# Stores of 128 partitions issued as two halves of 64, with a wait between the halves

**Profile.** The page is one execution under the profiler, slowest core; times in us unless marked ns, Lnnn a source line. Parts: engine busy times, 40 slices in busy tenths (PEclk is TensorE's granted clock), DMA queues, the critical chain, the costliest instruction groups (busy, mean ns, idle before and its releaser), DMA issues.

```text
span 1335.8 us, 4072 instructions
## 1 busy us (share of the span) xinstructions
PE 376.9 (28%) x1552; PEld 297.5 (22%) x1552; DVE 1119.6 (84%) x256; ACT 79.3 (6%) x133; POOL 0.7 (0%) x6
## 2 busy tenths in 40 slices
PE   6333223222323232223232222223231223232300
PEld 4222222211222221222222222222221222222200
DVE  7999989777998987698989768989977689989890
ACT  2000000000000000000000000000000000000000
POOL 0000000000000000000000000000000000000000
PEclk9555555555555555555555555555555555555555
DMA  9999999999999999999999999999999999999997
GB/s 393 435 428 437 431 434 430 428 427 432 434 430 437 429 426 430 430 427 439 434 428 428 424 429 436 430 434 430 435 417 427 436 435 428 438 428 435 427 438 334
DMA packets 23346, 571.21 MB, mean 428 GB/s; under 512 B 2592, under 2 KB 2592, under 8 KB 2848
## 3 DMA queue, kind: packets, MB, share of 16 engines
q1 hardware_dynamic: 19872, 545.79, 95.2%
q10 hardware_dynamic: 3456, 25.17, 4.5%
HBM read 34.08 MB, written 536.87 MB: 427 GB/s over the span
## 4 chain that ended last, share of the span: by engine, by line
DMA 70%; DVE 25%; issue 1%; DVEq 0%; PE 0%; ACT 0%; SPq 0%
DMA out_dram<-products 70%; DVE products L213 25%; DMA a_in<-in_r_inputs_A_dram 0%; DVEq L40 0%; PE proj L178 0%; PE t_psum L166 0%; DVEq L207 0%; ACT a_t L131 0%; SPq L91 0%; DVEq L203 0%
## 5 line engine op out<-in xcount | busy, mean ns | idle before, releaser
L213 DVE TENSOR_TENSOR products<-proj,b_in 128x4096 f32<-128x4096 f32 x256 | 1119.6, 4419 | 185.7 <-DMA out_dram<-products 171.4
L178 PE MATMUL proj<-w_t,a_t 64*128 64x64 f32 x1024 | 247.0, 419 | 887.4 <-DVE products L213 883.4
L178 PEld LDWEIGHTS proj<-w_t,a_t 64*128 64x128 f32 x1024 | 226.8, 323 | 941.5 <-issue 940.2
L131 ACT COPY a_t<-t_psum 64x512 f32<-64x512 f32 x128 | 74.2, 580 | 1174.5 <-PE t_psum L166 1174.5
L166 PE MATMUL t_psum<-ident,a_in 128*64 128x128 f32 x512 | 135.1, 419 | 0.6 <-DMA a_in<-in_r_inputs_A_dram 0.6
L166 PEld LDWEIGHTS t_psum<-ident,a_in 128*64 128x64 f32 x512 | 68.3, 158 | 25.1 <-DMA a_in<-in_r_inputs_A_dram 1.0
L159 PE MATMUL w_psum<-ident,products 128*64 128x128 f32 x16 | 3.8, 417 | 3.7 <-DMA products<-in_L_rec_W_dram 3.7
L121 ACT COPY w_t<-w_psum 64x512 f32<-64x512 f32 x4 | 4.0, 1108 | 5.8 <-PE w_psum L159 5.8
L159 PEld LDWEIGHTS w_psum<-ident,products 128*64 128x64 f32 x16 | 2.5, 166 | 4.2 <-issue 3.6
L121 ACT ACT_TABLE_LOAD x1 | 1.3, 1283 | 0.7 <-PEq L226 0.7
L84 POOL TENSOR_SCALAR_AFFINE_SELECT ident<-ident 128x128 f32<-128x128 f32 x1 | 0.3, 294 | 0.2 <-POOL ident L82 0.2
## 6 DMA issues: line engine op xcount, KB each, us to landing
out_dram<-products SPq DMA_DIRECT2D x128, 4096.0 KB, 30.1
a_in<-in_r_inputs_A_dram ACTq DMA_DIRECT2D x12, 1024.0 KB, 40.8
b_in<-in_r_inputs_B_dram ACTq DMA_DIRECT2D x12, 1024.0 KB, 51.8
a_in<-in_r_inputs_A_dram SPq DMA_DIRECT2D x4, 1024.0 KB, 11.1
b_in<-in_r_inputs_B_dram SPq DMA_DIRECT2D x4, 1024.0 KB, 13.1
products<-in_L_rec_W_dram SPq DMA_DIRECT2D x2, 256.0 KB, 3.9
```

Source lines behind the costliest of these rows:

```text
L131: nc.scalar.copy(a_t[:, k % 2, :], t_psum[k % 2][:]).then_inc(a_copied, 1)
L178: last = nc.tensor.matmul(proj[g % PROJ_SLOTS][:, q * E:(q + 1) * E], a_t[:, g % 2, q * P:(q + 1) * P], w_t[:, g * GROUP + q, :], start=Tr ...
L213: nc.vector.tensor_tensor(o, p_part, b_all, ALU.mult).then_inc(multiplied, 1)
```

**Starting point.**

| what | value |
|---|---|
| time, median of 3 runs (lowest to highest) | 1335.39 us (1335.26 to 1336.66) |
| the profiled execution's own time | 1337.59 us |
| its span | 1335.8 us |
| VectorE busy | 1119.6 us (84%) |
| VectorE idle before its multiplies, released by a store's landing | 171.4 us |
| TensorE matmul busy | 376.9 us (28%) |
| ScalarE busy | 79.3 us (6%) |
| one store, issue to landing, median | 30.1 us |
| HBM read / written | 34.08 MB / 536.87 MB |

**Computes.**

```python
# r_inputs_A, r_inputs_B: (2048, 32, 64) float32; W: (32, 64, 64) float32
proj = jnp.einsum('bfe,fde->bfd', inputs_A, W)
p = proj[:, :, None, :] * inputs_B[:, None, :, :]
return p.reshape(B_, F_ * F_, E_)          # (2048, 1024, 64) float32
```

**Modification.** Each store is issued as two DMAs of 64 partitions, both counted by the slot's semaphore, which so rises by 32 instead of 16 per store. Between the two, from the second store on, SyncE waits until the preceding store has landed with both of its halves. VectorE's wait for a free slot and the waits at the end count in steps of 32.

```diff
+    HALF = P // 2
+    LANDED = 2 * 16
...
             for k in range(STORES):
                 sp.wait_ge(multiplied, (k + 1) * OPS)
-                sp.dma_start(out_dram[k // GROUPS, k % GROUPS, :, :],
-                             products[:, k % OUT_SLOTS, :]).then_inc(stored[k % OUT_SLOTS], 16)
+                n, c, slot = k // GROUPS, k % GROUPS, k % OUT_SLOTS
+                sp.dma_start(out_dram[n, c, 0:HALF, :], products[0:HALF, slot, :]).then_inc(stored[slot], 16)
+                if k > 0:
+                    sp.wait_ge(stored[(k - 1) % OUT_SLOTS], LANDED * ((k - 1) // OUT_SLOTS + 1))
+                sp.dma_start(out_dram[n, c, HALF:P, :], products[HALF:P, slot, :]).then_inc(stored[slot], 16)
             for s in range(OUT_SLOTS):
-                sp.wait_ge(stored[s], 16 * len(range(s, STORES, OUT_SLOTS)))
+                sp.wait_ge(stored[s], LANDED * len(range(s, STORES, OUT_SLOTS)))
...
                     if k >= OUT_SLOTS:
-                        dve.wait_ge(stored[slot], 16 * (k // OUT_SLOTS))
+                        dve.wait_ge(stored[slot], LANDED * (k // OUT_SLOTS))
```

**After the run.** The edit cost 56.4% of the run time.

The changed kernel takes 2093.93 us (median of 4 runs, 2082.83 to 2114.52) against 1336.03 us before: a ratio of 1.564, 95% interval 1.560 to 1.568. The ratio leaves out the run of 2114.52 us, which fell in the chip's second, slower state. The profiled execution took 2083.73 us, its span is 2081.9 us.

What follows compares the result with a forecast made beforehand. The prediction took DMA transfers to bound the kernel: 128 stores at 9.76 us, 1249 us, would double to 2498, with the other 87 us staying or partly hidden, giving 2520 to 2585. It predicted 2530 us, range 1700 to 2610.

Steps and rivals of the forecast that it cites:

- Transfers bound the kernel: Whole run: all 16 DMA engines busy throughout at 430 GB/s; 9.76 us per store, VectorE busy for 8.77.
- The added wait by itself leaves the engines fed: Between stores: the first half of store k is queued while store k-1 ends, so waiting alone starves no engine.
- The 27 GB/s that one engine moves belong to the path into the partitions, not to the engine: SBUF reads: assumed the path limits, so a half of 64 partitions lasts as long as a whole store did.
- The wait keeps any engine from running more than a half ahead: Store halves: all engines draw on the same 64 partitions without spreading, so a store takes 19.5 us, not 9.76.
- the sum: Whole span: 1249 us of stores become 2498, the other 87 us stay or partly hide: 2520 to 2585 us.
- the opposite case: Store halves: half of the engines run nearly a half ahead, both halves are read mostly, about 1700 us.
- What stays of the span, 87 us: Loads, start and end outside the stores: 87 us stay, or hide in part under slower stores.
- The strongest case for not slower: Stores: engine's own limit, halves stream at 430 GB/s, only added records show, 1336 to 1356 us; same 0.08.

**Why the prediction was right in direction and mechanism, and too high in its number.**

The main cause of the measured 2094 us is the two parts of the change together. All 16 DMA engines work on the same 64 partitions for much of the time, and when they all do a 32 KB packet takes 2.55 us in place of 1.21. The wait for the store just before keeps the engines from drawing apart and using both halves at once. Shown by: halves without the wait took 1384 us, the same wait with 128 partitions in each DMA 1349 us, both together 2094 us; and with the wait moved back by one store the halves took 1382 us. The landings that each engine reports agree: without the wait 20 to 24 of the 32 landings of the next store came before the last landing of a store (from the ninth store on), with the wait moved back 7 to 14, and in the changed kernel none for 74 of 127 stores and 9 at most.

- *Transfers bound the kernel, at 9.76 us for each store (10.1 with the loads) against 8.77 of VectorE.* Right. After the change VectorE is out of the chain, and a store takes 16.1 us with the loads.
- *The added wait by itself leaves the engines fed.* Right: in the changed kernel the DMA engines are busy for 0.99 of the middle, and with the same wait but each store cut by columns, so that both of its DMAs take all 128 partitions, the kernel took 1348.5 us, 12 us more than before. The prediction allowed 20 us for the added DMAs by themselves.
- *The 27 GB/s that one engine moves belong to the path into the partitions, not to the engine, so 64 partitions give half the rate.* Right. This was a bet that nothing measured on the kernel before decided. With the second DMA of every store reading partitions 0 to 63 again the engines moved 206 GB/s, and the median 32 KB packet took 2548 ns, 2.1 times the 1213 of before: even slightly more than twice. The Trainium skill, page "SBUF — State Buffer", section "Door 1: The DMA port swizzle (why `[64,N]` ≈ `[32,N]`)", says that partitions 0 to 63 reach 8 of the 16 ports, for about 218 GB/s; the 206 GB/s agree with that to 6%.
- *The wait keeps any engine from running more than a half ahead, so they do not spread over both halves, and every store costs 2 x 9.76 = 19.5 us.* This is the step that failed, in its size. A store took 16.1 us. The lead that the wait still allows is already worth much: with that lead made useless, by reading the lower half twice, a store took 20.5 us and the kernel 2651 us. Nor is the lead capped at a half throughout: once a store has landed, the next second half and the first half after it can both be queued, and in 53 of the 127 stores some engine had landed its share of the next first half before the slowest had finished this store. So (16.1 - 10.1) / (20.5 - 10.1) = 58% of the full loss arose, where the sum took 100%; the mean time of a 32 KB packet (1219 ns before, 1914 changed, 2487 with the lower half read twice) says about the same, (1914 - 1219) / (2487 - 1219) = 55%. The sum described that other kernel (2530 to its 2651) and not this one. The prediction did name the opposite case, 1700 us with half of the engines nearly a half ahead, but only as the lower end of its range, without weighing it into the sum; the measured time lies between the two.
- *What stays of the span, 87 us, is added whole or in part.* Too small to matter. The 16.1 us include the loads, and 128 x 16.1 = 2061 us leave 21 us of the span of 2082 for the start and the end.
- *The strongest case for not slower: halves stream at full rate, 1336 to 1356 us.* Without the wait they nearly do, at 425 GB/s between 100 and 1300 us, though not from the start: the first 100 us ran at 288 GB/s. The reasoning of that case (the limit is the engine's own) is wrong all the same, as 206 GB/s shows; full rate is reached because the engines fall out of step. With the wait for the store just before it is not reached.

The Trainium skill bears on the last point too. Its page "SBUF — State Buffer", section "Can I just issue two DMAs to hit both halves?", answers no and gives 6% as the gain of two concurrent DMAs, on tiles at partitions 0 and 64, over a single one. The halves without a wait are not far from that at first, 237 GB/s from 35 to 69 us against the 206 of one half alone, 15% more; some eight stores after the start the same stream of halves runs at 430 GB/s. Here the measurement decides: the answer roughly fits the start, not a long stream in which nothing holds the engines in step.

What stays open. That it is two engines to a path is read from the factor of 2.1, not from a record of which engine read what. What first makes the engines come apart is not shown either, only that they do. Why the wait one store back settles at 16.1 us and not at 14 or 19 is not shown. A count of the leads at each border between halves was tried on a kernel whose odd stores send the upper half first: it took 2194 us where that count gave at least 2350, so the count isn't right in its details. That kernel, the one with the lower half read twice and the one with other rows in HBM (2063 us) were run once each. Only the lower half was read twice, never the upper.

**What to carry to other kernels.**

Let each DMA take all 128 partitions; if a store has to be cut, cut it by columns, which cost 0.8% here (16 KB for each partition) where halves of 64 partitions with the same wait cost 56%. A wait for "landed on all engines" is more than pacing: where transfers only reach full rate with the engines out of step, a wait one transfer back holds them in step, and one placed a single store further back cost nothing over no wait at all (1382 and 1384 us). Busy DMA engines prove nothing by themselves: read GB/s beside the busy share, and packet durations beside that.

**What the runs showed of the hardware that was not expected.**

Engines that start on the same half come apart by themselves and stay apart: without a wait 237 GB/s in the second slice of 34.6 us and 431 in the fifth, with the wait two stores back 239 and 431. When they read the same half throughout, a 32 KB packet takes 2.1 times as long, not 2.0: 2548 ns against 1213. And two changes that cost 48 and 12 us alone cost 758 us together.
